# Split expert loads, and causal attention with its maxima carried in a spare row of the queries

**Profiler page.** The page is one execution under the profiler, slowest core; times in us unless marked ns, Lnnn a source line. Parts: engine busy times, 40 slices in busy tenths (PEclk is TensorE's granted clock), DMA queues, the critical chain, the costliest instruction groups (busy, mean ns, idle before and its releaser), DMA issues.

```text
span 204.5 us, 4120 instructions; the slowest of 8 cores (199.5 to 204.5 us)
## 1 busy us (share of the span) xinstructions
PE 192.9 (94%) x1593; PEld 162.6 (79%) x1593; DVE 111.0 (54%) x399; ACT 89.1 (44%) x193; POOL 35.0 (17%) x78
## 2 busy tenths in 40 slices
PE   6797999899999999999899999999989999999993
PEld 4597998778768768788699998889867578779982
DVE  1598876563652652652766556792047942579100
ACT  2443321856576575565423214324347164432420
POOL 5285532020120120220400002041020000204100
PEclk9998888999999999999999888999999999999999
DMA  6999999600000000000000000000000000000001
GB/s 127 273 282 357 326 362 328 218 2 0 3 0 0 2 3 0 0 3 0 0 0 5 0 0 3 0 0 3 0 0 5 0 5 3 0 0 3 0 0 29
DMA packets 3158, 11.98 MB, mean 59 GB/s; under 512 B 449, under 2 KB 961, under 8 KB 2881
## 3 DMA queue, kind: packets, MB, share of 16 engines
q1 hardware_dynamic: 2992, 11.67, 18.0%
q10 hardware_dynamic: 146, 0.04, 0.1%
HBM read 11.58 MB, written 0.13 MB: 57 GB/s over the span
## 4 chain that ended last, share of the span: by engine, by line
PE 81%; DVE 8%; DMA 3%; ACT 3%; issue 2%; SPq 0%; DVEq 0%
PE ps L379 8%; PE ps L333 8%; PE ps L574 7%; PE ps L490 4%; PE ps L586 4%; PE ps L368 4%; PE ps L370 4%; PE ps L369 4%; PE ps L502 3%; DMA w<-w_in 3%; PE ps L655 2%; PE ps L603 2%; PE ps L436 2%; PE ps L423 2%; PE ps L319 2%; PE ps L439 2%
## 5 line engine op out<-in xcount | busy, mean ns | idle before, releaser
L1308 POOL TENSOR_TENSOR rstd<-mv,mhalf 128x1 f32<-128x1 f32 x28 | 15.0, 551 | 125.2 <-DVE mv L968 125.2
L333 PE MATMUL ps<-ident_b 128*128 128x256 bf16 x225 | 31.3, 279 | 0.0
L333 PEld LDWEIGHTS ps<-ident_b 128*128 128x128 bf16 x225 | 21.9, 102 | 5.7 <-issue 2.8
L810 ACT ACTIVATE wide<-ps 128x512 f32<-128x512 f32 x18 | 10.7, 597 | 28.2 <-PE ps L370 27.4
L379 PE MATMUL ps<-w,wide 128*128 128x128 f32 x144 | 21.1, 299 | 1.1 <-DVE wide L1017 1.1
L368 PE MATMUL ps<-z_high,w_high 128*128 128x256 f32 x64 | 20.4, 318 | 0.6 <-DVE w_low L1069 0.6
L379 PEld LDWEIGHTS ps<-w,wide 128*128 128x128 f32 x144 | 19.7, 212 | 1.3 <-DVE wide L1017 1.3
L370 PE MATMUL ps<-z_high,w_low 128*128 128x256 f32 x64 | 18.9, 296 | 0.0
L369 PE MATMUL ps<-z_low,w_high 128*128 128x256 f32 x64 | 18.9, 296 | 0.0
L1017 DVE TENSOR_TENSOR wide<-wide,ps 128x512 f32<-128x512 f32 x18 | 12.3, 685 | 11.3 <-ACT wide L810 9.3
L784 ACT COPY xT<-ps 128x128 f32<-128x128 f32 x26 | 6.8, 266 | 22.4 <-PE ps L319 18.8
(11 more groups left out here) (200 smaller groups left out, 381.8 us busy)
## 6 DMA issues: line engine op xcount, KB each, us to landing
w<-w_in SPq DMA_DIRECT2D x2, 2048.0 KB, 26.4
w<-w_in SPq DMA_DIRECT2D x9, 384.0 KB, 9.1
wb<-wb_in SPq DMA_DIRECT2D x4, 768.0 KB, 15.2
wa<-wa_in SPq DMA_DIRECT2D x1, 256.0 KB, 17.0
rope<-rope_in SPq DMA_DIRECT2D x1, 256.0 KB, 18.5
x<-x_in SPq DMA_DIRECT2D x1, 128.0 KB, 3.8
x_out<-x SPq DMA_DIRECT2D x1, 128.0 KB, 2.6
cols<-cols_in ACTq DMA_DIRECT2D x1, 32.5 KB
```

Source lines behind the costliest of these rows:

```text
L333: pe.matmul(ps[:, bank, 0:SPARE_WIDTH].rearrange("p (n c) -> p n c", c=P), ident_b[:], ident_b[:, None, :].broadcast_to([P, SPARE_WIDTH // ...
L810: act.activation(gate[:, e % 2, :], ps[:, UPG[e % 2], :], ACT.Silu).then_inc(silu_done, 1)
L1308: pool.tensor_tensor(rstd[:, t:t + 1], mv[:, t, 1:2], mhalf[:, t:t + 1], ALU.pow).then_inc(root_ready, 1)
```

**Timings so far.**

| what | value |
|---|---|
| median time, 3 runs | 204.39 us |
| the profiled execution: its own time | 206.25 us |
| its span, slowest core (others 199.5 to 203.8) | 204.5 us |
| TensorE busy (matmul) | 192.9 us, 94% |
| VectorE busy | 111.0 us, 54% |
| ScalarE busy | 89.1 us, 44% |
| GpSimd busy | 35.0 us, 17% |
| chain that ended last: TensorE, VectorE, DMA, ScalarE | 81%, 8%, 3%, 3% |
| granted clock, 5 to 19 us | 0.95 |
| granted clock, 153 to 176 us | 1.00 |

**Task.**

```python
x = x + 0.5 * ffn0(ln(x))     # 8 experts, top 2, plus one shared expert  <- loads
x = x + attn0(ln(x))          # four blocks of linear attention
x = x + 0.5 * ffn0(ln(x))
x = x + 0.5 * ffn1(ln(x))     # experts that choose tokens
x = x + attn1(ln(x))          # causal attention                         <- maxima
x = x + 0.5 * ffn1(ln(x))

def attn1(x):                 # 16 heads of 8 features
    q, k, v = split(x @ W_attn + b_attn); q, k = rope(q), rope(k)
    att = where(causal, q @ k.T / sqrt(8), -inf)
    return (softmax(att) @ v) @ W_proj + b_proj

def ffn0(x):                  # gated: (silu(x @ w1) * (x @ w3)) @ w2
    return shared(x) + sum(cw[e] * expert[e](x) for e in range(8))
```

**Modification.** The up and down parts of the first two experts' weights are loaded apart, both up parts first. ScalarE issues the columns after x has landed, and the rows after its first cast.

The negated maxima go into row 24 of each 32-row group of a cleared tile (`mpad`); a matmul turns them and a second one adds the queries to them in PSUM; ScalarE copies the sum to `stq`, whose row 24 meets a row of ones in the keys. The second scores are then formed with `stq`, without `lower`, in all but one place (banks 4 and 5 of the second half). The order of the products in the attention changes with it.

```diff
-            for e in range(EXPERTS0):
+            for part, loaded in ((slice(0, 2 * H0), w0_loaded), (slice(2 * H0, W0), down_loaded)):
+                for e in range(2):
+                    sp.dma_start(w0[:, e, part], a["w0"][e][:, part]).then_inc(loaded[e], 16)
+            for e in range(2, EXPERTS0):
                 sp.dma_start(w0[:, e, :], a["w0"][e]).then_inc(w0_loaded[e], 16)
...
+                if call == 0:
+                    act.wait_ge(x_loaded, 16)
+                    act.dma_start(cols[:], a["cols"]).then_inc(cols_loaded, 16)
                 turned_columns(n)
                 for t in HALVES:
                     act.wait_ge(z_ready[t], scaled_at(n) + 1)
                 act.copy(z_high[:], z[:]).then_inc(zh_done, 1)
+                if call == 0:
+                    act.dma_start(rows[:], a["rows"]).then_inc(rows_loaded, 16)
...
+        mpad = wide[:, 0, :].bitcast(BF16).rearrange("p (t h c) -> p t h c", t=HT, h=HG)
+        mneg = mpad.rearrange("p t h (g r) -> p t g h r", r=ROWS)[:, :, :, :, MAX_ROW]
+        stq = w_high[:, 0:2, :].rearrange("p e c -> p (e c)").rearrange("p (h t) -> p h t", h=HG)
...
+                def with_maximum(t, hgs, bank):
+                    for k, hg in enumerate(hgs):
+                        pe.matmul(ps[:, bank, half(k)], mpad[:, t, hg, :], ident_b[:], start=(k == 0), stop=False, skip_group_check=True)
+                    o = ps[:, bank, 0:len(hgs) * P].rearrange("p (h t) -> p h t", t=P)
+                    pe.matmul(o, ident_r[:], q[:, hgs[0]:hgs[-1] + 1, half(t)], start=False, stop=True, skip_group_check=True).then_inc(row_ready, 1)
...
                 pe.wait_ge(max_done, 2)
-                masked((2, 3), cmaskT, P, HG, 0)
-                products(0, ALL, k, q, 0, 0, P, every)
-                lower(0, 0, LOW)
+                with_maximum(0, every, 3)
+                masked((2,), cmaskT, P, HG, 0)
                 pe.wait_ge(max_done, 3)
                 masked((4, 5), cmask, SEQ, 2, P)
                 products(4, LOW, q, k, P, 0, SEQ, (2, 3)).then_inc(s_ready, 1)
-                lower(0, 0, HIGH)
+                pe.wait_ge(row_done, 1)
+                products(0, LOW, k, ql, 0, 0, P, every).then_inc(t_ready, 1)
+                masked((3,), cmaskT, P, HG, 0)
+                products(0, HIGH, k, ql, 0, 0, P, every).then_inc(t_ready, 1)
                 pe.wait_ge(max_done, 4)
                 masked((6, 7), cmask, SEQ, 2, P)
                 products(4, HIGH, q, k, P, 0, SEQ, (2, 3)).then_inc(s_ready, 1)
+                pe.wait_ge(p_done, 1)
+                with_maximum(1, (0, 1), 0)
                 pe.wait_ge(max_done, 5)
                 products(4, LOW, k, q, 0, P, P, every, fresh=True)
                 lower(1, 4, LOW)
                 pe.wait_ge(p_done, 2)
                 masked((2, 3), cmaskT, P, HG, 0)
+                pe.wait_ge(row_done, 2)
+                products(0, HIGH, k, ql, P, P, P, (0, 1))
+                masked((0,), cmaskT, P, HG, 0)
                 pe.wait_ge(max_done, 6)
-                products(4, HIGH, k, q, 0, P, P, every, fresh=True)
-                lower(1, 4, HIGH)
-                products(0, HIGH, k, q, P, P, P, every)
-                lower(1, 0, HIGH)
-                masked((0, 1), cmaskT, P, HG, 0)
-                products(0, LOW, k, q, P, P, P, every)
-                lower(1, 0, LOW)
+                with_maximum(1, (2, 3), 1)
+                products(4, HIGH, k, ql, 0, P, P, (0, 1), fresh=True)
+                pe.wait_ge(row_done, 3)
+                products(4, HIGH, k, ql, 0, P, P, (2, 3), first=2).then_inc(t_ready, 1)
+                products(0, HIGH, k, ql, P, P, P, (2, 3), first=2).then_inc(t_ready, 1)
+                masked((1,), cmaskT, P, HG, 0)
+                products(0, LOW, k, ql, P, P, P, every).then_inc(t_ready, 1)
...
+                def rows_with_maximum(t, hgs, bank, n):
+                    act.wait_ge(row_ready, n)
+                    act.copy(stq[:, hgs, half(t)], ps[:, bank, 0:(hgs.stop - hgs.start) * P].rearrange("p (h t) -> p h t", t=P)).then_inc(row_done, 1)
+                rows_with_maximum(0, slice(0, HG), 3, 1)
                 act.wait_ge(t_ready, 1)
                 chances(0, 0, 0)
                 act.wait_ge(t_ready, 2)
                 chances(0, 2, 2)
+                rows_with_maximum(1, slice(0, 2), 0, 2)
                 act.wait_ge(t_ready, 3)
                 chances(1, 4, 0)
+                rows_with_maximum(1, slice(2, HG), 1, 3)
                 act.wait_ge(t_ready, 4)
                 chances(1, 6, 2)
...
+            pool.wait_ge(y_ready, PAIRS)
+            pool.memset(mpad, 0.0).then_inc(mpad_ready, 1)
             roots(LN_ATTN1)
```

More of the change, by code:

```diff
@@ L48 @@
 LOW_PART = (2, 1)
+MAX_ROW = PARTS * HD
 HIGHS = 4
@@ L66 @@
 COL_BV = COL_BE + EXP
-COL_B1 = COL_BV + 1
+COL_ONE = COL_BV + 1
+COL_B1 = COL_ONE + 1
 NCOL = COL_B1 + NBLK * FT
@@ L147, in macaron @@
         nident = sb("nident", [P, P])
+        ident_r = sb("ident_r", [P, P], F32R)
         warm = sb("warm", [P, SPARE_WIDTH], BF16)
@@ L220, in macaron @@
         vaug = sb("vaug", [P, HT, HEADS, ROWS])
-        mneg = sb("mneg", [P, HT, 4, HG], BF16)
+        mpad = wide[:, 0, :].bitcast(BF16).rearrange("p (t h c) -> p t h c", t=HT, h=HG)
+        mneg = mpad.rearrange("p t h (g r) -> p t g h r", r=ROWS)[:, :, :, :, MAX_ROW]
+        stq = w_high[:, 0:2, :].rearrange("p e c -> p (e c)").rearrange("p (h t) -> p h t", h=HG)
         ex = w0[:, 0:3 * 4 * BANK // W0, :].rearrange("p e c -> p (e c)").rearrange("p (n g t) -> p n g t", n=3, g=4)
@@ L243, in scale_bank @@
             return (0, 4) if n % 2 == 0 else (4, 5)
-        x_loaded, par_loaded = sem("x_loaded"), sem("par_loaded")
+        x_loaded, cols_loaded, rows_loaded = sem("x_loaded"), sem("cols_loaded"), sem("rows_loaded")
         w0_loaded = [sem(f"w0_loaded{e}") for e in range(EXPERTS0)]
+        down_loaded = [sem(f"down_loaded{e}") for e in range(2)]
         wb_loaded = [sem(f"wb_loaded{b}") for b in range(NBLK)]
@@ L282, in macaron @@
         s_ready, max_done = sem("s_ready"), sem("max_done")
-        ot0_done = sem("ot0_done")
+        mpad_ready, row_ready, row_done, ot0_done = sem("mpad_ready"), sem("row_ready"), sem("row_done"), sem("ot0_done")
         t_ready, p_done = sem("t_ready"), sem("p_done")
@@ L373, in down @@
                 def down(e):
+                    if call == 0 and e < 2:
+                        pe.wait_ge(down_loaded[e], 16)
                     pe.wait_ge(prod_done, E + e + 1)
@@ L391, in ffn0 @@
                 if call == 0:
-                    pe.wait_ge(par_loaded, 32)
+                    pe.wait_ge(cols_loaded, 16)
                 for t in HALVES:
@@ L690, in project @@
                               skip_group_check=True).then_inc(proj_ready, 1)
-                q, k = stk[:, 0], stk[:, 1]
+                q, k, ql = stk[:, 0], stk[:, 1], stq
                 LOW, HIGH, ALL = (0, 1), (2, 3), (0, 1, 2, 3)
@@ L933, in attn1 @@
                 turn(1)
-            act.dma_start(cols[:], a["cols"]).then_inc(par_loaded, 16)
-            act.dma_start(rows[:], a["rows"]).then_inc(par_loaded, 16)
             ffn0(0, LN_FFN0)
@@ L1078, in ffn0 @@
                     if call == 0 and 3 <= e < 3 + NBLK:
-                        dve.wait_ge(par_loaded, 32)
+                        dve.wait_ge(rows_loaded, 16)
                         kq = slice(ROW_KQ + 2 * P * (e - 3), ROW_KQ + 2 * P * (e - 2))
@@ L1092, in attn1_biases @@
                     own.did(dve.tensor_scalar(bst_low[:, n, :], bst[:, n, :], cols[:, COL_LOW + n:COL_LOW + n + 1], None, ALU.mult))
+                own.did(dve.tensor_scalar(bst[:, 1, :], bst[:, 1, :], cols[:, COL_ONE:COL_ONE + 1], None, ALU.add))
+                own.did(dve.tensor_copy(ident_r[:], ident[:]))
                 own.wait()
@@ L1238, in maximum @@
                                       AX.X, ALU.max, negate=True).then_inc(max_done, 1)
+                dve.wait_ge(mpad_ready, 1)
                 dve.wait_ge(s_ready, 1)
@@ L1386, in _marks @@
     row = np.arange(P) % ROWS
-    return np.stack([row // HD == part for part in LOW_PART], 1).astype(np.float32)
+    return np.stack([row // HD == part for part in LOW_PART] + [row == MAX_ROW], 1).astype(np.float32)
 def _laid_out(v):
@@ L1407, in _laid_out @@
     ba = v["L1_attn_b_attn"].reshape(3, P)
-    cols = cat([a0[n].T for n in COL_NAMES] + [ba[0:2].T, v["L0_ffn_router_w"].T, v["L1_ffn_gate_w"].T, _marks(),
-                np.broadcast_to(v["L0_ffn_experts_bias"][None, :], (P, EXP)), ba[2][:, None], a0["b1"].reshape(NBLK * FT, P).T], 1)
+    cols = cat([a0[n].T for n in COL_NAMES] + [ba[0:2].T, v["L0_ffn_router_w"].T, v["L1_ffn_gate_w"].T, _marks()[:, 0:2],
+                np.broadcast_to(v["L0_ffn_experts_bias"][None, :], (P, EXP)), ba[2][:, None], _marks()[:, 2:3], a0["b1"].reshape(NBLK * FT, P).T], 1)
     kq = np.stack([a0["bk"], a0["bq"]], 1)
```

**After the run.** The kernel now needs 1.8% more time.

| | before | after |
|---|---|---|
| median time | 204.41 us (204.33 to 204.50, 4 runs) | 208.16 us (206.92 to 209.00, 4 runs) |
| ratio, 95% interval | | 1.0185 (1.0135 to 1.0236) |
| profiled execution, its span | 206.25 us, 204.5 us | 209.00 us, 207.3 us |
| TensorE, VectorE, ScalarE, GpSimd busy | 192.9, 111.0, 89.1, 35.0 us | 196.9, 110.2, 90.1, 36.0 us |

The kernel became 1.85% slower, with 29 matmuls fewer.

A forecast was written before the change was run, and what follows sets the result against it. The prediction took TensorE to set the pace at the start and in the attention, with ScalarE a second bound there: 204.4 - 0.5 (start) - 0.9 (attention) = 203.0 us, range 202.2 to 204.1.

The forecast's parts named there:

- The cast of the second expert's weights: Start: ScalarE's w_high cast, at 8.73 us before, was to start near 8.2 us with 256 KB less loaded ahead.
- the logits' end: Start: the logits were to end at about 9.6 us, when the second expert's matmul would start instead of at 10.13 us.
- this case: Start: columns issued after x and behind the experts' loads hold the logits by over 1 us; any slower result 0.09.
- The 0.5 us of the split loads: Start: loading only the up parts of two experts first was to save 0.5 us ahead of the second expert.
- 1.2 us of TensorE's work: Attention: 3.1 us of lowering removed, less 1.2 us for turning and query copies and 0.65 us for split products.
- new waits: Attention: TensorE's waits for ScalarE's copies, the last ahead of the last products, were to take back about 0.3 us.
- 0.9 us: Attention: the gain forecast to remain, 1.2 us less about 0.3 us of new waits.
- The five lowering groups: Attention: five of six groups of eight lowering matmuls were to go, 0.62 us each, 3.1 us together.
- the sum: Whole kernel: 204.4 us less 0.5 us at the start and 0.9 us in the attention, 203.0 us.
- ScalarE's idle gaps: Attention: they were to absorb three copies, about 1.2 us, and a first exponential starting some 0.6 us later.
- a bound of its own: Attention: ScalarE as second bound, its last exponential still ending near 171.6 us, so outputs can end near 172.3 us.

**Why the prediction was wrong.**

The forecast was 203.0 us, 0.7% faster; the kernel took 208.16 us, 1.85% slower. **The cause is TensorE's clock and the wait ahead of it, in two places.** In the new attention the granted clock falls from 1.00 to 0.50 on some cores, which take 23.2 to 27.6 us instead of 21.7 us for the stretch up to the output projection. At the start the columns (33 KB of small parameters that the router's logits need), now issued after x and behind the expert loads, land late, and on 18 of 32 cores the clock falls there as well; with the columns issued first it fell on none of 32. On the slowest core of the trace the attention is the larger part, 4.1 us. Issuing the columns first and adding ten matmuls by zeros to the attention brought the changed kernel from 207.56 to 202.97 us on one chip, where the kernel before took 204.09 us (0.9963 of it, 0.9918 to 1.0009, so not clearly faster). That this lies near the forecast is chance: the attention, with the added work, took 22.9 us instead of 21.9 us, and the start gave more than was forecast.

**The cast of the second expert's weights was to start near 8.2 us, "and the matmul at about 9.6 us, when the logits end".** The cast came even sooner on core 0, at 6.88 us instead of 8.73 us. About 1 us of that is the split's: with the columns issued first the cast came at 7.6 us in the median of the cores, with the old loads on the same chip at 8.6 us. The failed step is the logits' end: it took for granted that the columns would be there by then. Issued at 3.33 us, while the DMA engines were busy with the expert loads (a share of 0.97), they took 6.48 us to land on the slowest core, and TensorE stood idle for 1.97 us; with the loads' part of the change alone they took 9.90 us on the worst core. Issued first, they were there on every core before the logits needed them. The prediction named this case and took it for remote (0.09 for any slower result). The Trainium skill, "DMA: Bandwidth & Descriptors" (Queues, rings and completion order), states that a DMA engine goes round-robin between queues, packet by packet; no run here shows the switching itself, only the 6.48 us.

**The 0.5 us of the split loads were there, and more.** With the columns first, TensorE came to the last up matmul of the third layer's first expert at 99.65 us in the median of the cores; with the old loads, in one trace on the same chip, at 101.55 us. With the columns late, in two traces there, it was 101.9 and 102.85 us, and 107.3 us on the worst core.

**In the attention 1.2 us of TensorE's work was to leave, of which new waits would take back 0.3 us.** This was mis-sized: where the clock did not fall, the stretch went from 21.9 to 21.7 us, a gain of 0.2 us and not 0.9 us. The five lowering groups were priced at 0.62 us each, the time of their row, in which a group overlaps what follows. On the chain of waits of the kernel before a group took 0.55 us, so five are 2.75 us and not 3.1 us (core 7):

```profile
162.36 0.55 PE ps L663 x8
```

The chain on core 7 of the changed kernel shows where more of it stayed:

```profile
156.67 1.23 DVE wide L1274
...
159.17 0.32 PE ps L660
159.49 0.59 PE ps L666 x8
160.08 0.32 PE ps L660 x2
...
161.82 0.55 PE ps L681 x8
162.38 0.43 PE ps L660 x2
162.81 0.37 PE ps L666 x4
163.18 0.32 PE ps L660
...
163.82 0.38 ACT w_high L949
164.20 0.04 issue
164.24 0.66 PE ps L666 x8
164.90 0.32 PE ps L660
```

A mask written by itself between products holds the chain for 0.32 us (L660), a pair in a row for 0.43 us, so each of the new single masks costs about 0.1 us more than its half of a pair. That is about 0.4 us for the four of them, which the sum did not have. ScalarE's last copy of query rows (L949) and its hand-overs hold TensorE for 0.44 us, where 0.3 us was forecast. VectorE's third maximum is now on the chain, where a later one was before. No run took these apart.

**The step that failed outright is one that the sum did not spell out: every duration in it was a price at the full clock of before, 1.00 from 153 to 176 us.** The change altered what TensorE does there, and with that the clock. Ahead of the fall on the slowest core TensorE was busy in 3.79 of 4.00 us, with 40 matmuls; in the kernel before, as far into the attention, it was busy in 3.88 us, with 59. It had lost full-array lowering matmuls, and the second scores ran on two of four row groups at a time. Ten matmuls of 128 rows by zeros in that place, which made the stretch 1.1 us longer, took the falls away on 16 of 16 cores; without them 9 of 32 cores fell, and with the old attention none of 16. So it is shown that the new attention brings the falls and that added matmuls there take them away. That it does so by loading the array more thinly fits, but is not shown: whether the rows used, the columns or the short waits decide was not taken apart, and a wait of the same length without matmuls was not tried. The Trainium skill, "TensorE: Matmul & The Clock Gate" (Part 1), gives the clock two states, 1.2 and 2.4 GHz, by how busy the engine has been: the trace agrees on the states (0.50 and 1.00, 1.03 against 0.62 us for eight lowering matmuls). It describes the low state as that of an idle engine; here it came to one that had been busy in 3.79 of the last 4.00 us, and the measurement decides.

**ScalarE's idle gaps were to absorb its three copies of query rows.** As a bound of its own ScalarE held: on core 7, which did not fall, it stood idle for 0.53 to 1.09 us ahead of the exponentials of the second scores, save the last ones, and the outputs, not ScalarE, ended the chain. But its last copy held TensorE up, as told above.

**What to carry to other kernels.**

Before taking work off TensorE in a stretch that runs at the full clock, ask what keeps it there: removed full-array matmuls may be worth less than the clock that falls without them, and on eight cores one fall sets the time. Price a load that is moved by when it will land among the loads already under way, not by its size. Look at the granted clock of every core and at the stretches of the undisturbed ones; a mean over the span hides both a gain and a fall.

**What was not expected of the hardware.**

- The same instructions in the same order fell to half the clock on 9 of 32 cores and not on the other 23, at nearly the same place, 12 to 13 us behind the first query/key projection.
- A fall of the clock there cost about 1.5 us on some cores (23.2 us for the stretch) and 4.3 us or more on others (26.0 to 27.6 us).
- 33 KB of columns took 5.1 to 9.9 us to land when issued amid the expert loads (32 cores), and 2.1 to 3.3 us when issued first (16 cores).
- A third granted clock, 0.81, came to all four cores of one die at 112 to 127 us in the kernel before. In the kernel after it came to cores 6 and 7 from 22 to 36 us and not to cores 4 and 5 of the same die, which ran at 1.00. The same page of the Trainium skill (Seeing it yourself) tells of a limit to 13/16 that takes the whole die; the trace agrees on the level, but not on the die, and the measurement decides.
